# Softmax denominators by 32x32 transpositions on VectorE, and the causal mask added in the instruction that takes the maximum

## What was changed

Three things. The denominators are no longer spread by a product: VectorE transposes the 32x32 blocks of the unnormalised sums, so that the denominator of a query stands beside its 16 sums, inverts the 12 columns (or 9) of denominators, multiplies, and transposes back. In items of maxima that hold one head and end on the diagonal, TensorE no longer adds the mask; VectorE adds it (zeros and the mask, from SBUF) and takes the maximum in one instruction, which also writes the sum to SBUF. The order is written with fixed places for turns and ends of chunks, and steps that prepare images beyond the last are left out, with their loads.

```diff
+def diagonal_alone(q):
+
+    tile, _, heads, first, n, _ = MAX_ITEMS[q]
+    return tile < TILES and heads == 1 and first + n == P * (tile + 1)
+
+
...
+END_OF_CHUNK = {4: [("norm", 0)], 5: [("output", 0)], 10: [("norm", 1)], 11: [("output", 1)]}
+TURN_AT = {3: 0, 6: 1, 7: 2, 8: 3, 12: 4}
+
+
 def attention_order():
 
-    order, maxima, later, turns = [], 0, [], 0
+    order, maxima = [], 0
     after = value_turns()
     for t in range(N_SETS):
-        step = later.pop(0) if later else []
-        order += [x for x in step if x[0] != "norm"] + [("scores", t)]
+        ends = END_OF_CHUNK.get(t, ())
+        order += [x for x in ends if x[0] == "output"] + [("scores", t)]
         until = min(N_MAX, -(-N_MAX * (t + 1) // (N_SETS - 2)))
         for x in after.get(t, ()):
             order.append(("values", x))
             if x in LAST_SET:
-                c = LAST_SET.index(x)
-                order.append(("gather", c))
-                later = [[("denominators", c), ("norm", c)], [], [("output", c)]]
+                order.append(("gather", LAST_SET.index(x)))
         items = [("max", q) for q in range(maxima, until)]
         order += items[:1]
-        order += [x for x in step if x[0] == "norm"]
-        if not step and t >= 3 and turns < 5:
-            order.append(("turn", turns))
-            turns += 1
+        order += [x for x in ends if x[0] != "output"]
+        if t in TURN_AT:
+            order.append(("turn", TURN_AT[t]))
         order += items[1:]
         if maxima < N_MAX == until:
             order.append(("shift", 0))
         elif maxima == N_MAX and ("shift_rows", 0) not in order:
             order.append(("shift_rows", 0))
         maxima = until
-    for x in later:
-        order += x
-    turns_left = [("turn", c) for c in range(turns, 6)]
-    return order + [("values", x) for x in after[N_SETS]] + [("gather", 2)] + turns_left + [
-        ("denominators", 2), ("project_v", 0), ("norm", 2), ("output", 2)]
+    return order + [("values", x) for x in after[N_SETS]] + [
+        ("gather", 2), ("turn", 5), ("norm", 2), ("project_v", 0), ("output", 2)]
 
 
 ORDER = attention_order()
 
-SHARED_KINDS = ("turn", "shift_rows", "denominators", "output")
-SHARED = [x for x in ORDER if x[0] in SHARED_KINDS]
+SHARED_KINDS = ("turn", "shift_rows", "output")
 
 PROLOGUE_SHARED = 3 * 6 + 1
+
+
+def owner(image, kind, x):
+
+    return image + {"max": 1, "shift": 1, "shift_rows": 1, "project_v": 2, "turn": 3}.get(kind, 0)
+
+
+def image_steps(image, images):
+
+    return [(kind, x) for kind, x in ORDER if 0 <= owner(image, kind, x) < images]
+
+
+def shared_uses(images):
+
+    uses, n = {(m, "turn", c): 6 * m + c + 1 for m in range(3) for c in range(6)}, PROLOGUE_SHARED
+    uses[0, "shift_rows", 0] = PROLOGUE_SHARED
+    for m in range(images):
+        for kind, x in image_steps(m, images):
+            if kind in SHARED_KINDS:
+                n += 1
+                uses[owner(m, kind, x), kind, x] = n
+    return uses
 
 
 class Image:
...
-        unnormed, recip, y = sb("unnormed", 384), sb("recip", 384), sb("y", 384)
+        unnormed, by_query, y = sb("unnormed", 384), sb("by_query", 384), sb("y", 384)
+        den_recip = sb("den_recip", 384 // 32)
         x2 = sb("x2", TP)
+        allowed, causal = [sb(f"allowed{k}", 512) for k in range(2)], sb("causal", 512)
 
 
         MAX_BANKS, SCORE_BANKS, SUM_BANK, SHARED_BANK = (0, 1), (2, 4), 6, 7
...
-        recip_ready = sem("recip_ready")
+        turned, inverted, scaled = sem("turned"), sem("inverted"), sem("scaled")
         y_ready = sem("y_ready")
         x2_stored = sem("x2_stored")
-        NSPLIT, NSHIFT, SHIFT_DMAS, N_CLEARED = 5, 5, 2 * 16, 11
-
-        def use(image, step):
-
-
-            return image.number * len(SHARED) + (PROLOGUE_SHARED + SHARED.index(step) + 1)
+        NSPLIT, NSHIFT, SHIFT_DMAS, N_CLEARED = 5, 5, 2 * 16, 13
+
...
-                    sp.wait_ge(shared_read, START + now.times(len(SHARED), PROLOGUE_SHARED))
-                    load_z(soon)
-                    load_hn(last)
-                    copy_biased(soon)
-
-                    sp.wait_ge(max_scores, START + soon.times(N_MAX))
-                    sp.wait_ge(biased_loaded[later.slot], START + later.of_slot(16))
-                    lay_out_split(later)
-                    place_shift(soon, use(now, ("shift_rows", 0)))
-
-                    sp.wait_ge(shared_read, START + use(now, ("output", 2)))
-                    sp.dma_start(bass.AP(dram["x2"].tensor, now.times(D * TP), [[TP, D], [1, TP]]), x2[0:D, :])\
-                      .then_inc(x2_stored, 16)
-                    sp.dma_start(bass.AP(dram["x2"].tensor, (images + k) * D * TP + i, [[TP, D], [1, 1]]),
-                                 x2[0:D, L:T], allow_slow_non_contiguous=True).then_inc(x2_stored, 16)
+                    if last.number < images:
+                        sp.wait_ge(v_ready, START + now.times(1, 2))
+                        sp.wait_ge(shared_read, START + use(soon, "turn", 5))
+                        load_hn(last)
+                    if soon.number < images:
+                        sp.wait_ge(scores, START + now.times(2 * N_SETS))
+                        copy_biased(soon)
+                    if soon.number < images:
+                        load_z(soon)
+                    if later.number < images:
+                        lay_out_split(later)
+                    if soon.number < images:
+                        place_shift(soon, use(soon, "shift_rows", 0))
+                    store_x2(now)
             sp.wait_ge(x2_stored, START + 32 * images)
-
-            for k in range(2):
-                n = images // 2
-                sp.wait_ge(hn_loaded[k], START + 16 * (n + 2 - k))
-                sp.wait_ge(split_loaded[k], START + (n + 1) * (16 * 2 * TERMS))
-                for fetched, by in ((z_loaded, 16), (biased_loaded, 16), (shift_placed, SHIFT_DMAS)):
-                    sp.wait_ge(fetched[k], START + by * (n + 1 - k))
 
...
-                    split_up(later, now.times(len(SHARED), PROLOGUE_SHARED))
+                    _, _, later, _ = turn_images(i, k)
+
+                    if later.number < images:
+                        split_up(later, use(later, "turn", 5))
 
...
-                            act.wait_ge(y_ready, START + now.times(3, x))
+                            act.wait_ge(turned, START + now.times(3, x))
...
+            dve.memset(causal[:, 0:512 - P], 0.0).then_inc(cleared, 1)
+            dve.tensor_copy(causal[:, 512 - P:512], chip.const(C_MASK_Q)).then_inc(cleared, 1)
...
-                b = MAX_BANKS[(m.slot * N_MAX + q) % 2]
+                b = MAX_BANKS[m.times(N_MAX, q) % 2]
                 if tile < TILES:
                     got = bank[b][:, 0:heads * n].rearrange("p (h n) -> p h n", h=heads)
+                    got = bank[b][:, 0:n] if diagonal_alone(q) else got
                     col = h * TILES + tile
                     to = mx[:, part, col:col + (heads - 1) * TILES + 1:TILES]
                 else:
                     got, to = bank[b][:, 0:n], mx[:, part, M_COLS - 1:M_COLS]
-                dve.tensor_reduce(to, got, AX_X, ALU.max).then_inc(max_taken, 1)
+                if diagonal_alone(q):
+                    dve.tensor_tensor_reduce(allowed[m.times(N_MAX, q) % 2][:, 0:n], got, causal[:, 512 - n:512], 1.0, -3e38,
+                                             ALU.add, ALU.max, mx[:, part, col:col + 1]).then_inc(max_taken, 1)
+                else:
+                    dve.tensor_reduce(to, got, AX_X, ALU.max).then_inc(max_taken, 1)
 
...
+            def normalize_chunk(m, c):
+
+                n, w = m.times(3, c), -(-(Q_CHUNKS[c][1] - Q_CHUNKS[c][0]) // 32) * 32
+                cells = by_query[:, 0:w].rearrange("p (b r) -> p b r", r=32)
+                ratio = den_recip[:, 0:w // 32]
+                dve.wait_ge(unnormed_ready, START + n + 1)
+                dve.transpose(by_query[:, 0:w], unnormed[:, 0:w]).then_inc(turned, 1)
+                dve.wait_ge(turned, START + n + 1)
+                dve.reciprocal(ratio, by_query[:, HD:w:32]).then_inc(inverted, 1)
+                dve.wait_ge(inverted, START + n + 1)
+                dve.tensor_tensor(cells, cells, ratio.unsqueeze(2).to_broadcast([P, w // 32, 32]), ALU.mult)\
+                   .then_inc(scaled, 1)
+                dve.wait_ge(scaled, START + n + 1)
+                if n > 0:
+                    dve.wait_ge(shared_ready, START + use_output(n - 1))
+                dve.transpose(y[:, 0:w], by_query[:, 0:w]).then_inc(y_ready, 1)
+
+            def add_residual(m, c):
+                lo, hi = Q_CHUNKS[c]
+                dve.wait_ge(shared_ready, START + use(m, "output", c))
+                if c == 0:
+                    dve.wait_ge(z_loaded[m.slot], START + m.of_slot(16, 16))
+                    dve.wait_ge(x2_stored, START + m.times(32))
```

(88 more changed lines are left out.)

## The computation

```python
h = _rmsnorm(x, ln1_w)
q = (h @ wq.T).reshape(Bx, Tx, NH, HD).transpose(0, 2, 1, 3)
k = (h @ wk.T).reshape(Bx, Tx, NKV, HD).transpose(0, 2, 1, 3)
v = (h @ wv.T).reshape(Bx, Tx, NKV, HD).transpose(0, 2, 1, 3)
q = q * cos + _rotate_half(q) * sin
k = k * cos + _rotate_half(k) * sin
...
scores = jnp.einsum('bhtd,bhsd->bhts', q, k) / jnp.sqrt(jnp.float32(HD))
causal = jnp.tril(jnp.ones((Tx, Tx), dtype=bool))
scores = jnp.where(causal[None, None], scores, jnp.float32(-1e+30))
att = jax.nn.softmax(scores, axis=-1)
y = jnp.einsum('bhts,bhsd->bhtd', att, v).transpose(0, 2, 1, 3).reshape(Bx, Tx, Cx)
x = x + y @ wo.T
```

## The kernel as it stood

| What | Before |
|---|---|
| Time, median of 3 (lowest to highest) | 3803.92 us (3802.94 to 3818.59) |
| Profiled execution: time, span | 3802.52 us, 3800.7 us |
| TensorE, VectorE, ScalarE, GpSimd busy | 3140.5 us, 2517.8 us, 1752.6 us, 672.3 us |
| First and last start of an exponential of the attention (L1226) | 654.5 us, 2324.4 us, which is 52.2 us for each of 32 images |
| Mean granted clock of TensorE | 0.935 |
| Recorded matmuls with the mask of queries (L1382) | 1056, 213.6 us busy |
| Reductions of maxima (L1270) | 1353, 822.6 us busy |

### Profiler output for the unedited kernel

One profiled execution on the slowest core, in us unless ns is written; L12 is line 12 of the kernel. 1 busy time (PEld: TensorE's weight loads), 2 busy tenths in 40 slices (PEclk: granted clock), 3 DMA queues, 4 the chain that ended last, 5 costly groups with the idle time before them and its releaser, 6 DMA issues. The chain is left out here.

```text
span 3800.7 us, 50188 instructions
## 1 busy us (share of the span) xinstructions
PE 3140.5 (83%) x18724; PEld 1407.5 (37%) x18724; DVE 2517.8 (66%) x3970; ACT 1752.6 (46%) x2747; POOL 672.3 (18%) x404
## 2 busy tenths in 40 slices
PE   6873337888888888888888886999999999999998
PEld 2321113444444444444444442333333333333333
DVE  3884434777767776777777675666666666666666
ACT  4653540444434444434444343555555555555554
POOL 0000003122221222211222211122222122122221
PEclk8986665999999999999999997999999999999999
DMA  3216754344433444333444333000001000000110
GB/s 116 87 61 170 188 144 86 54 80 81 80 63 62 79 81 78 71 65 70 80 81 81 68 58 68 23 23 23 23 23 28 26 23 23 23 23 23 29 31 12
DMA packets 87741, 238.30 MB, mean 63 GB/s; under 512 B 24704, under 2 KB 24704, under 8 KB 84204
## 3 DMA queue, kind: packets, MB, share of 16 engines
q1 hardware_dynamic: 87212, 233.66, 27.9%
q10 hardware_dynamic: 288, 1.44, 0.1%
HBM read 105.25 MB, written 81.87 MB: 49 GB/s over the span
## 5 line engine op out<-in xcount | busy, mean ns | idle before, releaser
L1270 DVE TENSOR_REDUCE a_maxima<-psum 128x1 f32<-128x512 f32 (+4 forms) x1353 | 822.6, 643 | 312.0 <-PE psum L1382 160.7
L1226 ACT ACTIVATE a_probs<-psum 128x516 f32<-128x516 f32 (+5 forms) x1152 | 628.1, 596 | 816.9 <-PE psum L1405 426.1
L1720 ACT ACTIVATE e_gate<-psum,unscale 128x512 f32<-128x512 f32 (+2 forms) x712 | 486.2, 686 | 602.3 <-PE psum L1962 592.5
L1962 PE MATMUL psum<-e_halves,w 128*128 128x512 f16 (+2 forms) x2846 | 726.7, 381 | 19.0 <-ACT e_gate L1720 19.0
L1855 DVE SCALAR_TENSOR_TENSOR e_hidden<-psum,unscale,e_gate 128x512 f32<-128x512 f32 (+2 forms) x711 | 528.1, 745 | 258.9 <-PE psum L1962 192.4
L1378 PE MATMUL psum<-a_split 96*128 96x512 bf16 (+3 forms) x1584 | 471.7, 341 | 104.4 <-DVE a_maxima L1270 92.8
L1962 PEld LDWEIGHTS psum<-e_halves,w 128*128 128x128 f16 (+2 forms) x2846 | 287.2, 107 | 501.9 <-issue 216.9
L1405 PE MATMUL psum<-a_biased 99*128 99x258 bf16 (+5 forms) x2304 | 418.2, 279 | 24.4 <-ACT a_probs L1226 17.6
L1972 PE MATMUL psum<-e_hidden,late 128*64 128x512 f32 (+1 forms) x1048 | 344.8, 629 | 62.9 <-DVE e_hidden L1855 62.5
L1177 POOL TENSOR_TENSOR a_qk<-a_by_cos,a_by_sin 96x1026 f32<-96x1026 f32 x34 | 80.2, 2358 | 1340.7 <-DVE a_x L1332 1284.5
L1423 PE MATMUL psum<-a_probs,a_values 128*32 128x258 f32 (+4 forms) x4608 | 311.3, 387 | 0.0
(11 more groups left out here) (231 smaller groups left out, 3832.6 us busy)
## 6 DMA issues: line engine op xcount, KB each, us to landing
a_biased<-a_split SPq DMA_DIRECT2D x33, 1154.2 KB, 9.6
a_split<-scratch_parts SPq DMA_DIRECT2D x204, 128.2 KB, 4.7
scratch_parts<-a_parts SPq DMA_DIRECT2D x34, 577.1 KB, 3.6
a_split<-scratch_parts SPq DMA_DIRECT2D x204, 64.1 KB, 5.0
a_hn<-scratch_hn SPq DMA_DIRECT2D x35, 256.5 KB, 5.9
e_x<-scratch_x SPq DMA_DIRECT2D x17, 513.0 KB, 4.3
e_h<-scratch_h SPq DMA_DIRECT2D x17, 513.0 KB, 5.1
a_z<-scratch_z SPq DMA_DIRECT2D x33, 256.5 KB, 4.7
```

Of the source, the lines that this page charges most:

```text
L1226: act.activation(pr[(2 * x + half) % RING][0:keys, :, 0:n], psum[0:keys, b:b + 2, 0:n], ACT.Exp, scale=HD ** -0.5)\
L1270: dve.tensor_reduce(to, got, AX_X, ALU.max).then_inc(max_taken, 1)
L1720: act.activation(gate[y % GATE_RING][0:held, :], bank[A_BANKS[y % 2]][0:held, :], ACT.Silu, scale=chip.unscale[0:held, 0:1]).then_inc(gate ...
L1962: ins = pe.matmul(to[0:held, :], weights[:, at:at + held], cut(halves[slot][b], c), start=part == 0, stop=part == 1)
```

## Forecast, written ahead of the run

TensorE was taken as nearest to full in attention, mostly waiting otherwise on VectorE. From 3804 us, 138 us (4.3 us per image over 32 images) and 16 us for the last image gave 3650 us, range 3600 to 3720.

## On the chip

New time over old: 1.0187, so slower.

The changed kernel took 3879.07 us (median, 3876.1 to 3886.07) against 3806.93 us of the kernel before: the ratio is 1.0187, 95% interval 1.016 to 1.0214. It is 1.9% slower; about 3650 us had been forecast. The profiled execution took 3876.1 us, its span is 3874.3 us.

What follows compares the result with a forecast made beforehand.

Steps and rivals of the forecast that it cites:

- the transpositions: VectorE, end of each chunk: two transpositions added per chunk, put at 559 ns, an elementwise pass over 384 columns.
- the fused maximum: VectorE, maxima on the diagonal: should cost a little more than the 681 ns reduction, 1 us per image.
- both engines' savings count: Attention stage: TensorE is busy about 44 of 52.2 us per image, so its savings count nearly in full, VectorE's partly.
- shorter waits: Attention: of VectorE's net 2.6 us less per image, 1 us counted, as shorter waits on banks and at an image's end.
- the rivals: Strongest way to be slower: fused add and maximum as two passes, kernel about 3910 us; chance of slower 0.05.
- 4.3 us less per image: Attention: TensorE's 3.3 us and 1 us counted from VectorE; over 32 images 138 us.
- 3.3 forecast: TensorE per image: three denominator products lost, 2.4 us, and 16 mask matmuls, 0.9 us; sum 3.3 us.
- the rival that the fused maximum would run as two passes: VectorE: about 1.35 us instead of 0.68, gains 11 us per image, becomes the limit; about 3910 us, slower 0.05.
- 2.6 were forecast: VectorE per image: loses 7.3 us of reciprocals, gains 3.7 us and 1 us for the fused maximum; net 2.6 us less.
- The last image: End of attention: without work for images that don't exist, about 32 us instead of 48, saving 16 us.
- the 16 mask matmuls: TensorE, items of one head touching the diagonal: removing these gives 0.9 us per image, not 3.5.

## Review

### Why the prediction was wrong

**The cause.** At the end of each chunk of queries VectorE divides the sums by their denominators (the normalisation), and TensorE multiplies the result with the output weights (the output product). The change moved the output products of the first two of three chunks one step earlier, to almost right behind the normalisation that makes their input. TensorE takes its work in order, so it stands still until VectorE has finished four dependent instructions (0.57, 0.23, 0.56 and 0.58 us), and behind the wait its clock is low for some us. In the changed kernel it waited for that input three times per image, 1.93 us each (the third wait has another cause, told below), and the granted clock of the stage was 0.89 instead of 0.99. With these two products put back one step, and the same instructions, the kernel took 3650 us instead of 3879, 3.75% less than the kernel before. Moving the same products one step earlier in the kernel before, with its old instructions, made that 5.2% slower. So it is the place, not the transpositions or the fused maximum.

**The step that failed.** The forecast counted what each engine does less, and said that both engines' savings count, TensorE's nearly in full. It read the shorter chain on VectorE only as shorter waits. The rewritten list in the diff was not laid beside the old one: the work of TensorE between the making of that input and its use fell by a whole step (scores, values, two or three products for the maxima), to one such product in the first chunk and two in the second. That is a new wait of about 2 us, twice per image, which no sum of durations shows; the forecast put it at nothing without a reason, and it was none of the rivals either.

**The clock was not in the forecast at all.** Filling the waits with 32 matmuls each whose results nobody uses, which takes neither work nor wait away, brought the clock of the stage to 0.97 and the time from 1.9% above the kernel before to 0.9% below it, about 3.5 us per image. Of the 7.0 us per image that lie between the changed kernel (55.1) and the one with the products put back (48.1), about half is the clock and the rest the waits. The traces bound it: TensorE ran at half clock for 12 us of each image in the changed kernel, which could cost 6 us at most.

**What was right, and what of it was luck.** 4.3 us less per image were forecast, from 52.2 to 47.9 us; with the two products put back it was 48.1, and the whole time 3650 us, the very number forecast. Where TensorE's clock does not fall, its busy time per image fell by 3.5 us (44.7 to 41.2, over 31 images), 3.3 forecast. The transpositions (569 and 578 ns, 559 assumed) and the fused maximum (685 ns, and 82 for its accumulator, against 681) were sized well, and the rival that the fused maximum would run as two passes did not occur. But that the sum came out so closely is partly luck. It still held a loss that nobody had counted, the third wait, worth about 1.5 us per image. With that gone as well, an image took 46.5 us, 5.8 less than before: the savings had been counted about as much too low. A part of it shows on VectorE: its busy time per image fell from 37.82 us to 36.05 in the changed kernel, 1.8 us where 2.6 were forecast, and to 34.50, by 3.3 us, without that loss.

**What was mis-sized.** The multiplication by the inverted denominators in the third chunk was taken as 0.46 us and was 2.07, because GpSimd's addition, which the change lets start earlier, ran beside it; this made the third wait of 2.0 us. With GpSimd started after the last output it took 0.458 us, and 1.2% of the time came back once the other waits were gone (3650 to 3603 us, on two chips whose kernel before took 3797 and 3788). The last image was put at 32 us instead of 48, a saving of 16. From last output product to last it took 53.6 us before and 40.8 in the changed kernel (2362.58 to 2403.35 us), and 36.1 with the products put back, which saves 17.5. And taking the 16 mask matmuls off TensorE was worth nothing by itself. The forecast had 0.9 us per image gained on TensorE, counted in full, and 1 us lost on VectorE, counted at less than half, so about 0.5 us or 17 us in all to the good. The fused maximum alone in the kernel before gave a ratio of 1.0026 (1.001 to 1.0042): VectorE's busy time did not grow (37.9 us per image against 37.8), but the granted clock of the attention, over the same 31 images, was 0.95 instead of 0.98.

**What stays open.** Why the fused maximum alone lowers the clock a little (0.925 to 0.933 against 0.932 to 0.940), and how much of the 5.2% of the moved outputs in the kernel before is due to the one turn (products and rotations for a later image) that moved with them. The rest of the savings that the forecast counted too low has no run of its own either.

### What to carry to other kernels

When a diff touches the order of work, write both orders out and, for each product, count the work that lies on its own engine between the making of its input and its use; a distance that shrinks below the length of the maker's chain is a new wait, whatever the durations say. A wait of 2 us on TensorE can cost nearly twice its length, since the clock can fall after it (here two such waits cost 7.0 us per image), so price it from the granted clock of small slices behind a wait; a wait that stands alone can cost just its length, as the third did once the others were gone. And look at which engine a transfer of work lets start earlier: here GpSimd, on top of a VectorE instruction that it held up.

### What the runs showed of the hardware

- TensorE's granted clock fell from 2.4 to 1.2 GHz in or after waits of 1.6 to 2.4 us in an otherwise busy stage, three times per image, for some 7 us in the stretch shown and about half of that in most; a pair of 384-column float32 matmuls then took 1.54 us instead of 0.86. Cheap matmuls in the wait kept the clock at 0.97 and made the kernel 2.8% faster. The wait of 2.0 us at the end of an image, with 2.0 us of small matmuls just ahead of it, left the clock of the stage at 0.99 when it was the only one; with the other two waits there, a slice at 0.52 followed it.
- A VectorE multiplication with both operands in SBUF took 2071 ns instead of 459 when an addition of GpSimd had begun before it, and ended 0.3 us after that (less than its own 0.46, so the records, rough on GpSimd, don't show the handing over itself). A transposition (one operand) beside the next addition took its usual 0.48 us. The Trainium skill, SBUF — State Buffer, section "SBUF: two separate sides", says that VectorE instructions with two SBUF inputs and GpSimd's share a pair of ports that one of them holds for a whole instruction; the trace agrees, at 2071 against 459 ns.
- Adding a mask from SBUF and taking the maximum over 512 columns from PSUM in one instruction took 685 ns, and a second record of 82 ns for the accumulator; the plain reduction took 681. In place of the reductions of 16 items per image this did not raise VectorE's busy time (37.9 us per image against 37.8).
